# GNN stack on one core: the last layer's sums over the nodes as three fp16 products of split operands

### Which function is being tuned?

```python
h1 = jnp.einsum('rni,rio->no', mean, W_rel) + x @ W_root + b_rgcn
xw = h1 @ W_gcn
deg = segment_sum(ones, dst) + 1.0
dinv = rsqrt(deg)
out = segment_sum(xw[src] * (dinv[src] * dinv[dst])[:, None], dst)
out = out + xw * (dinv * dinv)[:, None] + b_gcn
# the stack ends with layernorm(x + out)
```

### Which lines change?

`dinv * h` and `C` are each split into an fp16 high part and an fp16 rest, and each fp32 product of the sums becomes three fp16 products (high x high, high x low, low x high) in the same PSUM bank. So that the rows fit fp16, they are scaled by a power of two found from the running maximum of the weights (one extra VectorE `max` in each step) and the bias; `dinv_up` and `dinv_down` hold `dinv` with that factor and with its inverse. For half 0 the split of rows and of `C` happens during the root units, ScalarE making the high parts, VectorE the low ones; for half 1 the split of the rows stands behind the last edge unit. `C` arrives through three fp32 buffers. `times_wg` stays fp32.

```diff
+        CT_AT = [CT_UNIT + 7 * c // 4 for c in range(NT)]
+        CT_SPLIT = [u + 2 for u in CT_AT]
...
-                sp.wait_ge(e_added, UNITS + CT_UNIT + 2 * c + 2)
-                if c == HT:
-                    sp.wait_ge(wg_loaded, 32 + 16 * HT)
-                sp.dma_start(cT_late[0:rows(c), c, :], cT_dram[c * P:c * P + rows(c), :]).then_inc(wg_loaded, 16)
-            sp.wait_ge(wg_loaded, 32 + 16 * NT)
-            sp.wait_ge(scaled, NT)
+                sp.wait_ge(e_added, UNITS + CT_AT[c] + 2)
+                if c >= len(c_raw):
+                    sp.wait_ge(c_low_ready, CW0 + c - len(c_raw) + 1)
+                sp.dma_start(c_raw[c % len(c_raw)][0:rows(c), :], cT_dram[c * P:c * P + rows(c), :])\
+                    .then_inc(c_loaded[c % len(c_raw)], 16)
+            sp.wait_ge(split_low, NT)
...
+            def row_high(q, n):
+                r = rows(n)
+                nc.scalar.activation(h_high[q][n][0:r], hs[q][0:r, n, :], ACT.Copy, scale=dinv_up[0:r, n:n + 1])\
+                    .then_inc(split_high, 1)
+            def c_split(c):
+                act.wait_ge(c_loaded[c % len(c_raw)], CL0 + 16 * (c // len(c_raw) + 1))
+                nc.scalar.copy(c_high[0:rows(c), c, :], c_raw[c % len(c_raw)][0:rows(c), :]).then_inc(c_high_ready, 1)
...
+            act.wait_ge(e_added, HALVES * UNITS + 2)
+            for n in range(NT):
+                row_high(1, n)
...
+                nc.vector.tensor_tensor(wrun[:, 0:1], wrun[:, 0:1], wgm[:, :], ALU.max)
...
+            def row_low(q, n, count):
+                r = rows(n)
+                dve.wait_ge(split_high, SH0 + count)
+                nc.vector.scalar_tensor_tensor(h_low[q][n][0:r], hs[q][0:r, n, :], dinv_up[0:r, n:n + 1],
+                                               h_high[q][n][0:r], ALU.mult, ALU.subtract).then_inc(split_low, 1)
+            def c_rest(c):
+                r = rows(c)
+                dve.wait_ge(c_high_ready, CH0 + c + 1)
+                nc.vector.tensor_tensor(c_low[0:r, c, :], c_raw[c % len(c_raw)][0:r, :], c_high[0:r, c, :],
+                                        ALU.subtract).then_inc(c_low_ready, 1)
...
+            bias_top(1)
+            set_row_scale()
...
             dve.wait_ge(e_added, HALVES * UNITS + 2)
+            dve.wait_ge(uT_psum, len(SUM_GROUPS))
             for n in range(NT):
-                r = rows(n)
-                nc.vector.tensor_scalar(hs[1][0:r, n, :], hs[1][0:r, n, :], dinv[0:r, n:n + 1], None,
-                                        ALU.mult).then_inc(scaled, 1)
+                row_low(1, n, NT + n + 1)
...
+                acc = bank[j % UB][:, 0:b - a]
                 for c in cs:
                     rc = rows(c)
+                    high, low = (v[q][c][0:rc, k * P:(k + 1) * P] for v in (h_high, h_low))
...
-                    ins = nc.tensor.matmul(bank[j % UB][:, 0:b - a], hs[q][0:rc, c, k * P:(k + 1) * P],
-                                           cT_late[0:rc, c, a:b],
-                                           start=(c == 0), stop=(c == NT - 1))
+                    nc.tensor.matmul(acc, high, c_high[0:rc, c, a:b], start=(c == 0), stop=False)
+                    nc.tensor.matmul(acc, high, c_low[0:rc, c, a:b], start=False, stop=False)
+                    if q and j == 0:
+                        pe.wait_ge(split_low, NT + c + 1)
+                    ins = nc.tensor.matmul(acc, low, c_high[0:rc, c, a:b], start=False, stop=(c == NT - 1))
```

More of the change, by code:

```diff
@@ L125, in program @@
         smalli = sb("smalli", [P, NT], I32)
+        wrun = sb("wrun", [P, 2], F32)
+        hscale = sb("hscale", [P, 2], F32)
+        hexp = sb("hexp", [P, 2], I32)
+        dinv_up = sb("dinv_up", [P, NT], F32)
+        dinv_down = sb("dinv_down", [P, NT], F32)
         agg_oh = sb("agg_oh", [P, UT, P], F32R)
@@ L283, in program @@
         Wg = view(y_at, [KT, D])
-        cT_late = view(comb_at, [NT, N])
+        c_high = view(comb_at, [NT, N], F16)
+        c_low = view(comb_at + NT * N * 2, [NT, N], F16)
         share = view(share_at, [NT, D])
         uT = view(share_at + NT * D * 4, [HK, N])
+        c_raw = [view(share_at + NT * D * 4 + i * N * 4, [N]) for i in range(3)]
+        h_high = [[view(at + n * CH * 2, [CH], F16) for n in range(NT)] for at in (share_at, hs0_at)]
+        h_low = [[view(at + n * by, [CH], F16) for n in range(NT)]
+                 for at, by in ((hs0_at, CH * 4), (hs0_at + NT * CH * 2, CH * 2))]
         ot = [view(graw_at + i * D * 4, [D]) for i in range(2)]
@@ L290, in program @@
         tail_oh = [view(X2_at + i * P * 4, [P]) for i in range(2 * UT)]
-        assert share_at + NT * D * 4 + HK * N * 4 <= slot_at[-1] + WS and 2 * UT * P * 4 <= TB
+        assert share_at + NT * D * 4 + HK * N * 4 <= slot_at[-1] + WS and len(c_raw) * N * 4 <= HK * N * 4 and 2 * UT * P * 4 <= TB
+        assert share_at + NT * CH * 2 <= X1_at + TB
         assert NT * N * 4 <= 7 * KH * MT * 4 and KT * D * 4 == 3 * 4 * CH * 4
@@ L386, in program @@
         e_hi, e_lo, e_sum, e_added = sem("e_hi"), sem("e_lo"), sem("e_sum"), sem("e_added")
-        wg_loaded, scaled, uT_psum, uT_ready, share_psum, share_ready = (sem(n) for n in (
-            "wg_loaded", "scaled", "uT_psum", "uT_ready", "share_psum", "share_ready"))
+        wg_loaded, split_low, uT_psum, uT_ready, share_psum, share_ready = (sem(n) for n in (
+            "wg_loaded", "split_low", "uT_psum", "uT_ready", "share_psum", "share_ready"))
         x1_added, rest_added = sem("x1_added"), sem("rest_added")
@@ L392, in program @@
         out_stored = [sem("out_stored0"), sem("out_stored1")]
+        c_loaded, CL0 = x_loaded[0:3], 16
+        c_high_ready, CH0 = cT_ready, NT * len(NBANKS)
+        c_low_ready, CW0 = x1_lo, 7 * (NT // 2)
+        split_high, SH0 = x1_hi, 7 * (NT // 2)
         TLOW = 2048 // P
@@ L467, in program @@
         CT_UNIT = 21
+        CT_AT = [CT_UNIT + 7 * c // 4 for c in range(NT)]
+        CT_SPLIT = [u + 2 for u in CT_AT]
+        assert CT_SPLIT[-1] + 1 < ROOT_UNITS
         assert HALVES == 2 and NT % 2 == 0
@@ L1379, in share_out, with root_high @@
                     ins = nc.scalar.activation(share[0:r, n, q * CH:(q + 1) * CH], bank[3 + q][0:r, 0:CH], ACT.Copy,
-                                               scale=dinv[0:r, n:n + 1])
+                                               scale=dinv_down[0:r, n:n + 1])
                 ins.then_inc(share_ready, 1)
+            def row_high(q, n):
+                r = rows(n)
+                nc.scalar.activation(h_high[q][n][0:r], hs[q][0:r, n, :], ACT.Copy, scale=dinv_up[0:r, n:n + 1])\
+                    .then_inc(split_high, 1)
+            def root_high(t):
+                for half in range(2):
+                    act.wait_ge(root_added, ROOTS * t + 2 * half + 1)
+                    row_high(0, half * HT + t)
+            def c_split(c):
+                act.wait_ge(c_loaded[c % len(c_raw)], CL0 + 16 * (c // len(c_raw) + 1))
+                nc.scalar.copy(c_high[0:rows(c), c, :], c_raw[c % len(c_raw)][0:rows(c), :]).then_inc(c_high_ready, 1)
             def piece_out(m):
@@ L1398, in _ @@
                 tail_index(0, UNITS, u)
+                for m, t in root_slots(u - 1) if u else ():
+                    if m == 3:
+                        root_high(t)
+                if u in CT_SPLIT:
+                    c_split(CT_SPLIT.index(u))
             for m in range(len(PIECES)):
@@ L1798, in edge_add @@
                                         ALU.add).then_inc(e_added, 1)
+            nc.vector.memset(wrun[:, :], 0.0)
             nc.vector.memset(credit[:, 4:5], 0.0).then_inc(e_lo, 2 * UT)
@@ L1825, in m4_add, with bias_top, set_row_scale @@
                 add_out(s, 4, t, 1, 0, y)
+            def bias_top(q):
+                after(nc.vector.tensor_reduce(wrun[:, 1:2], hs[q][:, 0, :], AX.X, ALU.max, apply_absolute_value=True))
+                after(nc.vector.tensor_tensor(wrun[:, 0:1], wrun[:, 0:1], wrun[:, 1:2], ALU.max))
+            def set_row_scale():
+                e, f = hexp[:, 0:1], hexp[:, 1:2]
+                after(nc.vector.tensor_scalar(e, wrun[:, 0:1].bitcast(I32), 23, None, ALU.logical_shift_right))
+                after(nc.vector.tensor_scalar(e, e, -1.0, float(2 * 127), ALU.mult, ALU.add))
+                after(nc.vector.tensor_scalar(e, e, 240.0, 1.0, ALU.min, ALU.max))
+                after(nc.vector.tensor_scalar(f, e, -1.0, float(2 * 127), ALU.mult, ALU.add))
+                for k, (v, d) in enumerate(((e, dinv_up), (f, dinv_down))):
+                    after(nc.vector.tensor_scalar(hscale[:, k:k + 1].bitcast(I32), v, 23, None, ALU.logical_shift_left))
+                    after(nc.vector.tensor_scalar(d[:, :], dinv[:, :], hscale[:, k:k + 1], None, ALU.mult))
+            def row_low(q, n, count):
[8 more added lines that the diff above has]
+                                        ALU.subtract).then_inc(c_low_ready, 1)
             def keep_inverse(s):
@@ L1952, in _ @@
```

(33 more changed lines are left out.)

### Where does the old version spend its time?

The page is one execution under the profiler, slowest core; times in us unless marked ns, Lnnn a source line. Parts: engine busy times, 40 slices in busy tenths (PEclk is TensorE's granted clock), DMA queues, the critical chain, the costliest instruction groups (busy, mean ns, idle before and its releaser), DMA issues.

```text
span 3544.9 us, 59389 instructions
## 1 busy us (share of the span) xinstructions
PE 3221.1 (91%) x17127; PEld 1999.3 (56%) x17127; DVE 2246.1 (63%) x4612; ACT 1446.4 (41%) x2673; POOL 1644.4 (46%) x1373
## 2 busy tenths in 40 slices
PE   6989988988989999999999999999999988678888
PEld 4544458975555555555556666666666644334545
DVE  8989998778645444444446777878787844323224
ACT  3767737655333323233333545455454521000010
POOL 3720000004465565656414565655656446666661
PEclk9999999998999999999999999999999999889899
DMA  3020011022433233333334555645555544664441
GB/s 90 2 72 0 0 56 76 12 74 67 122 128 122 96 115 113 106 114 106 122 117 158 168 191 167 200 153 188 162 176 186 149 151 129 193 180 131 136 106 53
DMA packets 231357, 415.40 MB, mean 117 GB/s; under 512 B 38068, under 2 KB 180787, under 8 KB 231270
## 3 DMA queue, kind: packets, MB, share of 16 engines
q1 hardware_dynamic: 170400, 271.76, 22.4%
q0 software_dynamic: 60480, 142.01, 15.2%
q10 hardware_dynamic: 390, 0.50, 0.0%
HBM read 262.73 MB, written 151.32 MB: 117 GB/s over the span
## 4 chain that ended last, share of the span: by engine, by line
PE 65%; DVE 13%; issue 8%; another core or an unknown queue 4%; POOL 4%; ACT 2%; DVEq 2%; DMA 2%; SPq 0%; ACTq 0%; POOLq 0%
PE bank L2324 16%; PE bank L2321 16%; PE bank L2323 15%; PE bank L2310 5%; DVE arena L1568 3%; POOL placed_dram L760 3%; PE bank L2550 2%; PE bank L2298 2%; PE bank L2297 2%; PE bank L2223 2%; PE bank L2561 2%; DVE arena L1630 2%; PE bank L2163 2%; DVE arena L1668 1%
## 5 line engine op out<-in xcount | busy, mean ns | idle before, releaser
L2321 PE MATMUL bank<-arena 128*128 128x384 f16 x3675 | 1210.2, 329 | 65.6 <-ACT arena L1203 42.6
L2324 PE MATMUL bank<-arena 128*128 128x384 f16 x3675 | 1208.7, 329 | 3.4 <-issue 3.4
L2323 PE MATMUL bank<-arena 128*128 128x384 f16 x3675 | 1208.6, 329 | 2.7 <-issue 2.7
L1203 ACT ACTIVATE arena<-bank,winv 128x384 f32<-128x384 f32 x700 | 397.6, 579 | 1000.9 <-PE bank L2324 835.2
L1810 DVE SCALAR_TENSOR_TENSOR arena<-bank,winv,arena 128x384 f32<-128x384 f32 x525 | 314.4, 613 | 416.7 <-PE bank L2324 387.6
L2321 PEld LDWEIGHTS bank<-arena 128*128 128x128 f16 x3675 | 362.5, 99 | 330.5 <-ACT arena L1203 51.9
L2324 PEld LDWEIGHTS bank<-arena 128*128 128x128 f16 x3675 | 362.3, 99 | 246.4 <-issue 12.5
L2323 PEld LDWEIGHTS bank<-arena 128*128 128x128 f16 x3675 | 362.8, 99 | 242.1 <-issue 20.1
L1735 DVE SCALAR_TENSOR_TENSOR arena<-arena,wscale 128x1152 f16<-128x1152 f32 x245 | 365.6, 1527 | 197.5 <-ACT arena L1136 188.6
L822 POOL DMA_INDIRECT arena<-y_half,idx_now x360 | 399.9, 1111 | 184.2 <-issue 103.0
L809 POOL DMA_INDIRECT w_now<-rel_inv_dram,idx_now x360 | 345.9, 961 | 246.6 <-ACT idx_now L1188 145.7
(11 more groups left out here) (247 smaller groups left out, 4219.6 us busy)
## 6 DMA issues: line engine op xcount, KB each, us to landing
y_half<-arena SPq DMA_DIRECT2D x306, 384.0 KB
arena<-in_L_gnn_W_rel_dram SPq DMA_DIRECT2D x68, 1152.0 KB
arena<-y_half,idx_now POOLq DMA_INDIRECT x720
y_half<-arena SPq DMA_DIRECT2D x34, 294.0 KB
w_now<-rel_inv_dram,idx_now POOLq DMA_INDIRECT x360
cT_dram<-arena SPq DMA_DIRECT2D x1, 5625.0 KB
arena<-cT_dram SPq DMA_DIRECT2D x9, 625.0 KB
arena<-in_x_dram SPq DMA_DIRECT2D x10, 384.0 KB, 9.3
```

What stands on the lines that cost most here:

```text
L1203: nc.scalar.activation(y[half][:, :, c * CQ:(c + 1) * CQ], acc, ACT.Copy, scale=scale).then_inc(r_copied, 1)
L2321: nc.tensor.matmul(acc, h, w_hi[m - 1][:, k, :], start=fresh and k == 0, stop=False, skip_group_check=True)
L2323: nc.tensor.matmul(acc, h, w_lo[m - 1][:, k, :], start=False, stop=False, skip_group_check=True)
L2324: ins = nc.tensor.matmul(acc, l, w_hi[m - 1][:, k, :], start=False, stop=k == KH - 1, skip_group_check=True)
```

### How long did it take before?

| | |
|---|---|
| time, median of 3 | 3533.65 us (3531.19 to 3538.75) |
| profiled execution | 3546.62 us, span 3544.9 us |
| granted TensorE clock, mean of the span | 0.966 of full |
| TensorE busy | 3221.1 us (91%) |
| VectorE / ScalarE / GpSimd busy | 63% / 41% / 46% |
| L2550 (sums), fp32, from 2900 us on | 360 matmul instructions, two for each product |
| L2561 (times `W_gcn`), fp32 | 240 matmul instructions |

### What happened to the run time?

About level: a run takes 0.34% more time than it did.

The changed kernel takes 3543.08 us (median of 12 runs, 3534.18 to 3551.79) beside 3531.32 us for the kernel before (12 runs): ratio 1.0034, 95% interval 1.0022 to 1.0046. It is 12 us slower; 14 us less had been forecast. The two profiled executions hide this: their spans are 3545.1 and 3544.9 us, because the profiled execution of the kernel before was 15 us above its median.

The account below looks back on a forecast made before the run. TensorE alone was taken to set the time after the last edge unit, and the gathers beside the edge units. The terms -14.4 + 1 + 1 - 3 + 1.5, about -14 us, gave 3520 us, range 3508 to 3535 us.

Parts of the forecast that it names:

- shorter products in the last stage: Half 1's sums after the last edge unit: fp16 groups take 48.6 us in all instead of 63.0, 14.4 us less.
- An fp16 matmul of 512 columns: Sums of half 1: estimated at 0.221 us from 0.166 us for 384 columns; 30 in a wide group, 6.6 us.
- The narrow groups may be held up by their weight loads: Three groups of 226 columns in half 1, 2.9 us each: weight loads may give 1 us back.
- The split before the first product: Start of half 1's sums: ScalarE, then VectorE replace one scaling of 0.416 us, delaying the start by about 1 us.
- VectorE's closing of the last five tiles: End of the last stage: follows as before, with no change in time counted.
- Beside the edge units half 0 saves 3 us: Half 0's sums: TensorE work falls about as much as in half 1, but gathers set the pace; 3 us gained.
- The splits in the root units: Root units: the splits fall on idle engines; no time was counted for them in the sum.
- The running maximum and the small instructions: Maximum in 35 steps and a few small instructions at the tail's start: cost 1 to 2 us, 1.5 in the sum.
- The named way to the other side: Root units: ten C loads each some 3 us late lose 30 us, about 3550 us; slower by over 0.2% given 0.10.

### Why was the prediction wrong?

The forecast was 3520 us, 14 us less than before, with 14.4 us saved by shorter products in the last stage and 3 us beside the edge units. The kernel became 12 us slower (3531.32 to 3543.08 us, ratio 1.0034, 1.0022 to 1.0046).

That is a miss of 26 us, and it has two parts. The last stage, from the last edge add on VectorE to the end of the span, was forecast 12.4 us shorter and became 1.2 us longer (116.9 to 118.1 us). What lies ahead of it was forecast 1.5 us shorter and became 9 to 11 us longer.

**The main cause.** The change puts ten VectorE instructions that read two tensors each (the low parts of the rows of half 1, the rests that fp16 high parts leave) at the head of the last stage, at the moment when GpSimd does its 20 adds into the shares. The two engines take turns instead of running side by side: each low part takes 1985 ns on the mean, as long as one GpSimd add (1977 ns), where it takes 617 ns in the root units, which hold no such adds. The ten took 19.3 us, TensorE got one tile for each of them, and its granted clock fell to 0.50 (the 1.2 GHz level) from 3435 to 3455 us. The first four groups of sums took 42.2 us instead of the 25.9 us that four groups take at the pace of the later ones; about 3 us of that lie behind the last low part, in groups that began at the low clock. With GpSimd's adds held back until the low parts are done, and nothing else changed, the ten took 5.4 us, the clock stayed at 1.00, the last stage shrank from 118.1 to 102.3 us (116.9 us in the kernel before) and the kernel became faster than before: ratio 0.9967 (0.9957 to 0.9978). The same edit on top of a fourth product in half 0 took the time from 3567.8 to 3549.26 us and the last stage from 118.3 to 104.0 us. So this wait is shown to be worth 14 to 16 us of the last stage, and it is what turned a gain into a loss.

The Trainium skill states the rule, in SBUF — State Buffer, section "SBUF: two separate sides": VectorE and GpSimd share one pair of ports as an exclusive lock, and a VectorE instruction with two SBUF inputs takes it against a GpSimd one that reads SBUF. This trace agrees: 2.1 us for each low part beside the adds, 0.6 us without them.

The row of the kernel before gave no warning because the ten scalings that the low parts replace ran almost wholly ahead of the adds: they started from 3428.6 to 3431.6 us at 0.416 us each, and the first add started at 3431.5 us. Only the last scaling met an add, and that add took 2.12 us instead of 1.81 us.

**Step by step.**
- An fp16 matmul of 512 columns costs 0.221 us and a group of 30 costs 6.6 us: right. The wide groups after the first four take 6.48 us.
- The narrow groups may be held up by their weight loads, 1 us back: not seen. A narrow group and a product with `W_gcn` together start every 6.79 us (3508.91 - 3502.12), which leaves 2.9 us for the group, as forecast without the hold-up.
- The split before the first product, first on ScalarE, then on VectorE, delays the start by about 1 us: the failed step. For the start itself it holds: TensorE sat idle 1.74 us before its first product of half 1, against 1.19 us before. But in the first group TensorE needs a fresh low part for each of the ten tiles of nodes. Those were priced as if VectorE were alone, and beside GpSimd they cost 14 to 16 us more than without. The profile of the kernel before already showed GpSimd's 20 adds from 3431.5 to 3468.8 us, in the very stretch where the low parts would stand. With the two kept apart the last stage came to 102.3 us, 14.6 us less than before; the forecast for it was 12.4 us less.
- VectorE's closing of the last five tiles follows as before: right, about 4.46 us a tile.
- Beside the edge units half 0 saves 3 us because the gathers set the pace: the pacing fits, the saving did not come. With two, three or four fp16 products the sums of half 0 took 178 to 187 us in all seven profiles, and 180.4 and 168.1 us with fp32. From the first matmul of the sums to the last edge add the changed kernel took 5.0 us more in one pair of profiles and 9.8 us more in the other.
- The splits in the root units fall on idle engines, at no cost: wrong about GpSimd. The ten low parts of C on VectorE lengthened ten gather instructions from 0.95 to as much as 2.23 us, 7 us in all, and at the first matmul of the sums 3 to 4 fewer gathers had been issued than in the kernel before. With the low parts of C left out the gathers were short again, but the kernel's time ahead of the last stage was not seen to fall, so what this costs the kernel is open.
- The running maximum and the small instructions cost 1 to 2 us: not contradicted. In the two profiles taken side by side the tail begins 1.0 us earlier, not later, and the kernel without the maximum came to 1.0016 (1.0004 to 1.0028) of the kernel before, which leaves room for a few microseconds.
- The named way to the other side, late tiles of C that hold up the root units and cost 30 us, did not happen: from the first gather to the first matmul of the sums it is 259.6 us in the changed kernel and 259.5 us in the one before.

**What stays open.** Of the 12 us, 9 to 11 arise before the last edge add, and their cause is not shown. The tail begins no later than before. The gathers, which set the pace in the tail, take longer from the first to the last: 529.8 and 531.5 us in the changed kernel, 524.8 and 527.5 us before. The lengthened gathers of the root units are a candidate for these 4 to 5 us, but leaving out the low parts of C still left 4 us ahead of the last stage, about as much as with them (3 and 5 us, with the adds moved and with the maximum left out), each give or take 4 us. The waits of the gathers for TensorE over the sums of half 0 are another sign: 3.8 and 4.2 us in the two profiles before, 11.5 to 25.7 us in all seven of changed kernels. A fourth product, with which TensorE was as busy there as before, did not take them away, and left 13 and 6 us ahead of the last stage. Longer code or the mere number of instructions may have a part. No run isolates it.

### What carries over to other kernels?

Before a VectorE instruction is priced from its mean duration elsewhere, look up what GpSimd does in the stretch where the new one will stand; if the new one reads two tensors from SBUF, count the longer duration of the two for each of them, or order one behind the other. The same look is due for the engine on the other side, whose instructions can be lengthened too, as the gathers were here. One wait on an engine with time to spare was worth 14 to 16 us. Work taken off an engine that paces nothing gains nothing there: where gathers set the rhythm, two, three and four products took the same time.

### What did the runs show that was not expected?

- A VectorE instruction of 0.6 us and a GpSimd add of 1.8 us, issued in rows beside each other, alternate strictly: VectorE gets one instruction done for each add (nine times in a row, 2.08 us apart), while GpSimd loses only about 0.25 us an add (two adds start 4.16 us apart instead of 3.65 us).
- A GpSimd instruction that issues a gather can lose more than it takes: 0.95 us by itself, up to 2.23 us beside one VectorE subtraction of 1.45 us with two tensors read.
- Short bursts of TensorE, 7.3 us busy out of 10, with 1.5 us between a burst's last weight load and the next, ran at a granted clock of 0.50 (0.51 and then 0.67 in the second profile of the same kernel), so the wait also halved the speed of what stood between the waits.
- Two executions of the kernel before differ by 12.3 us in the sums of half 0 (180.4 and 168.1 us) and not at all in the last stage (116.9 us twice). A single pair of profiles had shown no difference between the kernels where 12 runs of each show 12 us.
